# Expert biases of a mixture-of-experts kernel: added at eviction for every token, with the unrouted constant subtracted in the output step

**Profiler page.** One profiled execution on the slowest core, in us unless ns is written; L12 is line 12 of the kernel. 1 busy time (PEld: TensorE's weight loads), 2 busy tenths in 40 slices (PEclk: granted clock), 3 DMA queues, 4 the chain that ended last, 5 costly groups with the idle time before them and its releaser, 6 DMA issues. The chain is left out here.

```text
span 226.4 us, 3882 instructions
## 1 busy us (share of the span) xinstructions
PE 195.7 (86%) x1190; PEld 151.8 (67%) x1190; DVE 153.2 (68%) x464; ACT 104.2 (46%) x283; POOL 61.4 (27%) x100
## 2 busy tenths in 40 slices
PE   0866799698886798998699999999999999999993
PEld 0645476386555476576477697868776788888882
DVE  7488971478893469375965847986999476667441
ACT  2100023916401337633757464978473673484540
POOL 7177020136032000020220044221504054215341
PEclk9995555969996769999799999999999999999999
DMA  6863259103123102000001200110000000000001
GB/s 197 334 203 114 71 187 349 49 1 104 41 53 120 40 22 47 7 3 1 0 1 20 54 0 4 35 35 3 0 23 0 4 0 1 23 3 0 0 3 46
DMA packets 16680, 12.45 MB, mean 55 GB/s; under 512 B 8565, under 2 KB 15957, under 8 KB 16533
## 3 DMA queue, kind: packets, MB, share of 16 engines
q1 hardware_dynamic: 14476, 6.90, 10.7%
q10 hardware_dynamic: 2184, 5.32, 6.7%
HBM read 8.44 MB, written 0.52 MB: 40 GB/s over the span
## 5 line engine op out<-in xcount | busy, mean ns | idle before, releaser
L1121 POOL TENSOR_TENSOR ctok<-ctok,cT 128x256 f32<-128x256 f32 x28 | 20.5, 731 | 37.8 <-DVE cT L1044 36.7
L962 DVE TENSOR_REDUCE mx<-dve_bank 128x2 f32<-128x512 f32 x32 | 20.8, 685 | 14.7 <-PE dve_bank L536 14.6
L814 ACT ACTIVATE hx<-act_bank,we 128x256 f32<-128x256 f32 x32 | 15.3, 477 | 25.6 <-PE act_bank L692 25.5
L765 ACT ACTIVATE pT<-act_bank 128x512 f32<-128x512 f32 x32 | 17.7, 596 | 15.1 <-PE act_bank L552 14.8
L1072 POOL TENSOR_SCALAR veps<-mv 128x2 f32<-128x2 f32 x16 | 3.1, 194 | 75.0 <-DVE mv L896 74.6
L1044 DVE SCALAR_TENSOR_TENSOR cT<-dve_bank,we,hx 128x256 f32<-128x256 f32 x32 | 14.9, 479 | 6.5 <-PE dve_bank L697 6.3
L689 PE MATMUL act_bank<-xw,we 128*128 128x256 f32 x64 | 19.2, 382 | 0.0
L690 PE MATMUL act_bank<-xw,we 128*128 128x256 f32 x64 | 19.0, 379 | 0.0
L697 PE MATMUL dve_bank<-hx,we 128*128 128x256 f32 x64 | 18.4, 387 | 0.3 <-ACT hx L815 0.3
L794 ACT ACTIVATE p<-act_bank,nm 128x256 f32<-128x256 f32 x32 | 14.7, 482 | 5.9 <-DVE nm L988 5.4
L1037 DVE TENSOR_TENSOR xw<-xnT,dve_bank 128x512 f32<-128x512 f32 x16 | 10.8, 679 | 7.2 <-PE dve_bank L682 7.2
(11 more groups left out here) (174 smaller groups left out, 459.2 us busy)
## 6 DMA issues: line engine op xcount, KB each, us to landing
we<-pack_e ACTq DMA_DIRECT2D x1, 1932.0 KB, 11.2
kstack<-parts SPq DMA_DIRECT2D x12, 128.0 KB, 2.3
qstack<-parts SPq DMA_DIRECT2D x12, 128.0 KB, 2.1
w2h<-head_weights SPq DMA_DIRECT2D x16, 96.0 KB, 2.4
cT<-ctx_features SPq DMA_DIRECT2D x4, 256.0 KB, 4.3
ctok<-ctx_tokens ACTq DMA_DIRECT2D x1, 1024.0 KB, 6.5
wb<-pack_b ACTq DMA_DIRECT2D x1, 594.5 KB, 7.6
xs<-x_tokens SPq DMA_DIRECT2D x4, 128.0 KB, 3.4
```

Of the source, the lines that this page charges most:

```text
L765: act.activation(pT1[:, i].rearrange("p c t -> p (c t)"), bank[:], ACT.Exp, scale=HD1 ** -0.5).then_inc(act_done, 1)
L814: act.activation(hx[:, k % EXPERT_BUFS, 0, :], bank[:, 0:T], ACT.Silu, bias=X("b1")[:, i:i + 1])
L962: dve.tensor_reduce(mx[:, b, :, i], bank[:].rearrange("p (t s) -> p t s", t=TT), AX.X, ALU.max).then_inc(dve_done, 1)
L1121: ins = pool.tensor_tensor(yT[:, b % 2, :], yT[:, b % 2, :], prod[:, k % EXPERT_BUFS, :], ALU.add)
```

**Timings so far.**

| what | before |
|---|---|
| median of 3 runs | 229.65 us (228.5 to 229.66) |
| profiled execution | 228.23 us |
| its span in the profile | 226.4 us |
| mean granted clock of TensorE | 0.917 |
| TensorE busy | 195.7 us (86%), 1190 matmuls |
| VectorE busy | 153.2 us (68%) |
| ScalarE busy | 104.2 us (46%) |
| GpSimd busy | 61.4 us (27%) |

**Computes.**

```
# L1_ffn, D = H = 128, E = 8 experts, K = 2 per token
scores = softmax(xt @ gate_w.T)
top_vals, idx = top_k(scores, K)
weights = take_along_axis(scores, idx)
xs = xt[:, None, :] * weights[:, :, None]
y = 0
for e in range(E):
    mask = (idx == e)
    h  = silu(xs @ w1[e].T + b1[e])
    x2 = h @ w2[e].T + b2[e]
    x3 = xs @ w3[e].T + b3[e]
    y += sum(x2 * x3 * mask[:, :, None], axis=1)
z = (silu(xt @ sw1.T) * (xt @ sw2.T)) @ sw3.T
out = x + tanh(g_ffn[1]) * (y + z)
```

**Change tried.** The bias b3 is no longer added by a matmul. ScalarE's eviction of the w3 product adds it for every token, routed or not. For an unrouted token of expert e the sum then holds a constant vector (w2[e] silu(b1[e]) + b2[e]) * b3[e]. This constant is computed once (steps `unrouted` and `unrouted_t`), and `y4` adds it times (routing - 1), by one more matmul per half of the tokens. The routing rows hold m - 1 in place of m. The tile b3s, its load, its preparation on VectorE and its memset go; two smaller tiles are cleared in its place. VectorE's `wide` waits for the whole `up` step two pairs back through the eviction ring's semaphore. ORDER is new, and has 32 filler matmuls where it had 18.

```
@@ ORDER (first lines and last lines)
-stat:0.0 xn:0.0 k:0.0 norm:0.0 q:0.0 v:0.0 stat:1.0 gates:0.0 k:1.0 xn:1.0 v:1.0 norm:1.0+2 plan_a:0.0 s1:0.0 s1:0.1
-s1:0.2 s1:0.3 q:1.0 s1:0.4 s1:0.5 s1:0.6 s1:0.7 max1:0.0+1 stat:2.0 stat:3.0 s1:1.0 plan_b:0.0 plan_c:0.0 s1:1.1
...
-gate:3.0 down:2.3 shared:2.0 down:2.4 up:2.6 shared:3.0 down:2.5 gate_t:3.0 up:2.7 wide:3.0 down:2.6 wide:3.1 down:2.7
-up:3.0 up:3.1 up:3.2 wide:3.2 down:3.0 down:3.1 down:3.2 up:3.3 wide:3.3 up:3.4 up:3.5 down:3.3 down:3.4 up:3.6 up:3.7
-down:3.5 down:3.6 down:3.7 y4:2.0 y4:3.0
+stat:0.0 xn:0.0 k:0.0 norm:0.0 q:0.0 v:0.0 stat:1.0 gates:0.0 k:1.0 xn:1.0 v:1.0+1 norm:1.0+2 plan_a:0.0 s1:0.0
+s1:0.1+1 s1:0.2 s1:0.3 q:1.0 s1:0.4 s1:0.5 plan_b:0.0 s1:0.6 s1:0.7 max1:0.0+1 stat:2.0 s1:1.0+3 stat:3.0 s1:1.1
...
+up:0.5 xn:1.3 scale2:2.2 pt2:2.0+1 up:0.6 scale2:2.3 pt2:2.1 pt2:2.2 down:0.4 down:0.5 pt2:2.3 up:0.7 pv2:2.0 norm:1.3
+pv2:2.1 gate:1.0 down:0.6 qkv2:3.0 y2:2.0 plan_c:3.0 down:0.7 gate_t:1.0+1 stat:2.2 s2:3.0+1 s2:3.1 wide:1.0+1
+wide:1.1 scale2:3.0 y4:0.0 up:1.0 xn:2.2 up:1.1 norm:2.2 scale2:3.1 scale2:3.2 pt2:3.0 pt2:3.1 pt2:3.2+1 scale2:3.3
...
+up:2.3 up:2.4 xn:3.3 norm:3.3 wide:2.3 down:2.2 up:2.5 gate:3.0 down:2.3 down:2.4 shared:2.0 up:2.6 shared:3.0+1
+down:2.5 gate_t:3.0 up:2.7 wide:3.0 down:2.6 wide:3.1 up:3.0 up:3.1 down:2.7 up:3.2 wide:3.2 down:3.0 down:3.1 up:3.3
+down:3.2 wide:3.3 up:3.4 up:3.5 down:3.3 down:3.4 up:3.6 up:3.7 down:3.5 down:3.6 down:3.7 y4:2.0+1 y4:3.0
@@ -675,7 +678,7 @@
                 elif what == "wide":
                     if i == 0:
                         if b == 0:
-                            pe.wait_ge(consts_made, 3)
+                            pe.wait_ge(consts_made, 2)
                         pe.wait_ge(act_done, ACT_AT[("gate_t", b, 0)] + 1)
                     bank = take_dve(nd)
                     for e in range(2):
@@ -687,10 +690,19 @@
                     pe.wait_ge(dve_done, DVE_AT[("wide", b, i // 2)] + 1)
                     xe = xw[:, i // 2 % 2, i % 2, :]
                     pe.matmul(bank[:, 0:T], X("w1")[:, i * D:(i + 1) * D], xe, start=True, stop=True)
-                    pe.matmul(bank[:, T:2 * T], X("w3")[:, i * D:(i + 1) * D], xe, start=True, stop=False
-                              ).then_inc(up_read, 1)
-                    pe.matmul(bank[:, T:2 * T], b3s[:, i, :], gT[:, b, :], start=False, stop=True
+                    pe.matmul(bank[:, T:2 * T], X("w3")[:, i * D:(i + 1) * D], xe, start=True, stop=True
                               ).then_inc(act_full, 1)
+                elif what == "unrouted":
+                    pe.wait_ge(silu_b1_done, 1)
+                    bank = take_dve(nd)
+                    for e in range(E):
+                        mm = pe.matmul(bank[:, e:e + 1], X("w2")[:, e * D:(e + 1) * D], silu_b1[:, e:e + 1],
+                                       start=True, stop=True)
+                    mm.then_inc(dve_full, 1)
+                elif what == "unrouted_t":
+                    pe.wait_ge(unrouted_done, 1)
+                    bank = take_act(na)
+                    pe.transpose(bank[0:GATE_ROWS, 0:P], unrouted_cols[:], ident).then_inc(act_full, 1)
                 elif what == "down":
                     pe.wait_ge(act_done, ACT_AT[("up", b, i)] + 1)
                     bank = take_dve(nd)
@@ -705,11 +717,14 @@
                 elif what == "y4":
                     bank = take_dve(nd)
                     pe.wait_ge(dve_done, DVE_AT[("shared", b, 0)] + 1)
+                    pe.wait_ge(act_done, ACT_AT[("unrouted_t", 0, 0)] + 1)
                     pe.wait_ge(prod_read, E * (b + 1))
                     for t in range(TT):
+                        pe.matmul(bank[:, t * D:(t + 1) * D], gT[:, b, t * P:(t + 1) * P], unrouted[:],
+                                  start=True, stop=False)
                         for c in range(HALVES):
                             pe.matmul(bank[:, t * D:(t + 1) * D], gs[:, b % 2, c, t * P:(t + 1) * P],
-                                      X("sw3")[:, c * D:(c + 1) * D], start=(c == 0), stop=False)
+                                      X("sw3")[:, c * D:(c + 1) * D], start=False, stop=False)
                         mm = pe.matmul(bank[:, t * D:(t + 1) * D], yT[:, b % 2, t * P:(t + 1) * P], ident,
                                        start=False, stop=True)
                     mm.then_inc(dve_full, 1)
@@ -757,7 +772,6 @@
                         act.dma_start(ctok[:], ctx_tok.rearrange("b (t p) d -> p (b t) d", p=P)
                                       ).then_inc(ctok_in, 16)
                         act.dma_start(sel_f, sel_in).then_inc(gate_rows_in, 16)
-                        act.dma_start(b3_f, b3_in).then_inc(gate_rows_in, 16)
                         act.dma_start(we[:], pack_e).then_inc(we_in, 16)
                 elif what == "st1":
                     if b >= 1:
@@ -812,7 +826,14 @@
                     if k >= EXPERT_BUFS:
                         act.wait_ge(dve_done, DVE_AT[expert(k - EXPERT_BUFS)] + 1)
                     act.activation(hx[:, k % EXPERT_BUFS, 0, :], bank[:, 0:T], ACT.Silu, bias=X("b1")[:, i:i + 1])
-                    act.copy(hx[:, k % EXPERT_BUFS, 1, :], bank[:, T:2 * T]).then_inc(act_done, 1)
+                    act.activation(hx[:, k % EXPERT_BUFS, 1, :], bank[:, T:2 * T], ACT.Identity, bias=X("b3")[:, i:i + 1]
+                                   ).then_inc(act_done, 1)
+                elif what == "unrouted":
+                    act.wait_ge(we_in, 16)
+                    act.activation(silu_b1[:], X("b1"), ACT.Silu).then_inc(silu_b1_done, 1)
+                elif what == "unrouted_t":
+                    act.wait_ge(gate_pad, 1)
+                    act.copy(unrouted[0:GATE_ROWS, :], bank[0:GATE_ROWS, 0:P]).then_inc(act_done, 1)
                 elif what == "shared":
                     if b >= 1:
                         act.wait_ge(dve_done, DVE_AT[("shared", b - 1, 0)] + 1)
@@ -837,13 +858,9 @@
             dve.tensor_copy(counts_w[:, 1, :], qkf[:, 0, 0:P])
 
             def make_gate_rows():
-                dve.wait_ge(gate_rows_in, 32)
+                dve.wait_ge(gate_rows_in, 16)
                 dve.wait_ge(gate_pad, 1)
                 dve.tensor_copy(sel[0:GATE_ROWS].rearrange("p e n -> p (e n)"), sel_f).then_inc(consts_made, 1)
-                link(dve.tensor_copy(b3_hi, b3_f))
-                dve.scalar_tensor_tensor(out=b3s[0:GATE_ROWS].rearrange("p e n -> p (e n)"), in0=b3_hi.bitcast(F32),
-                                         scalar=C("alpha")[0:GATE_ROWS, :], in1=b3_f, op0=ALU.mult, op1=ALU.add
-                                         ).then_inc(consts_made, 1)
 
             def split(step, k):
 
@@ -1013,7 +1030,7 @@
                         ins = dve.tensor_scalar(m1[:, b, t, :], iota, gidf[:, b, t, 0:1], None, ALU.is_equal)
                     link(ins)
                     for t in range(TT):
-                        ins = dve.scalar_tensor_tensor(out=gpack[:, b, t, 2 * E:3 * E], in0=iota,
+                        ins = dve.scalar_tensor_tensor(out=m1[:, b, t, :], in0=iota,
                                                        scalar=gidf[:, b, t, 1:2], in1=m1[:, b, t, :],
                                                        op0=ALU.is_equal, op1=ALU.add)
                     link(ins)
@@ -1021,18 +1038,19 @@
                     link(dve.reciprocal(grec[:, b], gsum[:, b]))
                     for t in range(TT):
                         ins = dve.scalar_tensor_tensor(out=wsel[:, b, t, :], in0=gexp[:, b, t, :],
-                                                       scalar=grec[:, b, t:t + 1], in1=gpack[:, b, t, 2 * E:3 * E],
+                                                       scalar=grec[:, b, t:t + 1], in1=m1[:, b, t, :],
                                                        op0=ALU.mult, op1=ALU.mult)
                     link(ins)
                     link(dve.tensor_copy(whi[:, b], wsel[:, b]))
-                    dve.tensor_copy(gpack[:, b, :, 3 * E:4 * E], gpack[:, b, :, 2 * E:3 * E])
+                    for r in (2, 3):
+                        dve.tensor_scalar(gpack[:, b, :, r * E:(r + 1) * E], m1[:, b], -1.0, None, ALU.add)
                     dve.tensor_copy(gpack[:, b, :, 0:E], whi[:, b].bitcast(F32))
                     dve.tensor_tensor(gpack[:, b, :, E:2 * E], wsel[:, b], whi[:, b].bitcast(F32), ALU.subtract
                                       ).then_inc(gpack_done, 1)
                 elif what == "wide":
                     pair = b * E // 2 + i
                     if pair >= 2:
-                        dve.wait_ge(up_read, 2 * pair - 2)
+                        dve.wait_ge(act_full, ACT_AT[("up", (2 * pair - 3) // E, (2 * pair - 3) % E)] + 1)
                     dve.wait_ge(act_done, ACT_AT[("norm", b, 3)] + 1)
                     dve.tensor_tensor(xw[:, i % 2], xnT[3][:, b % 2, :].unsqueeze(1).to_broadcast([P, 2, T]),
```

(31 more changed lines are left out.)

58 lines of the change are left out of this document (33 added, 25 removed).

**Estimate beforehand.** TensorE was taken to bound the kernel from about 130 us; +4.2 against -3.8 us there, perhaps 1 us shorter through waits, and about 0.5 us from the early order gave 228.2 us, range 224.3 to 231.3 us.

**Outcome.** New time over old: 0.965, so faster.

The changed kernel took 223.87 us (median of 4 runs, 220.23 to 225.68), the kernel before 229.35 us beside it (4 runs, 228.5 to 229.66); the ratio is 0.965, 95% interval 0.956 to 0.974. The ratio is taken over the undisturbed executions, of the changed kernel the two of 220.23 and 222.16 us, and so is not the quotient of the medians (0.976). The kernel before has no run under 228.5 us here, but beside the experiments, on two chips, it ranged from 224.1 to 229.6 us with mean granted clocks of 0.939 to 0.910. So an execution's clock has to be read beside its time, and 0.965 likely shows the gain too large: against the medians there (226.82 and 229.23 us) the changed kernel's 223.87 us is only 1.3% and 2.3% less.

A forecast was written before the change was run, and what follows sets the result against it.

The forecast's parts named there:

- the last 100 us or so in which TensorE is busy: From about 130 us on: terms of +4.2 against -3.8 us, about even, perhaps 1 us shorter as some work falls into waits.
- the early part: Early, where TensorE waits at a low clock: ten extra fillers can raise it, the new order saves another 0.5 us or so.
- the price of the constant: On TensorE: sixteen one-column instructions and a transpose, estimated at 0.1 us each, add 1.7 us.
- TensorE bounds the kernel from 130 us on: TensorE is busy 19.69 of 20 us between 190 and 210 us, so work removed there should come off the time.
- The price of a bias matmul: In each `up` step on TensorE: 0.12 us, not its displayed 0.47 us; removing all 32 saves 3.8 us.
- The eight correction matmuls: In `y4` on TensorE: eight small added matmuls, estimated at 0.1 us each, 0.8 us together.
- The four fillers added in that part: In TensorE's busy part: about four of fourteen more fillers, at 0.43 us each, add 1.7 us.
- ScalarE's longer eviction is hidden: ScalarE's second eviction grows from 368 to about 475 ns, 3.4 us over 32, hidden except 0.1 us at the end.
- The fillers and the constant cost their full price while the early clock stays low: Strongest way to slower: busy-part fillers and the new order's waits cost fully, giving 231.5 us; slower had chance 0.23.

**Why the sign was right and the size too small.**

The main cause of the outcome is the new order of the steps together with its fillers, in the half of the kernel ahead of the experts, and not the bias change, which as placed costs time. With the bias added by matmuls as before and only the order and fillers new, the kernel took 221.9 us (219.8 to 222.9), where the kernel before took 229.2 us (224.2 to 229.6) on the same chip; the full change, measured apart from it, took 223.9 us (220.2 to 225.7). With the bias change alone, in the old order, it took 230.3 us (228.3 to 234.1). The prediction said 228.2 us with a range down to 224.3 us; the direction was right, the gain was 5.5 us by the medians where 1.4 was forecast. Part of the 5.5 us is the clock of the four executions of the kernel before beside it (228.5 to 229.7 us); by the lowest times on record, 220.2 against 224.1 us, the gain is 3.9 us. The direction was in part luck: the part that was to give most of the gain, the last 100 us or so in which TensorE is busy, was forecast 1 us shorter and came out 4.4 us longer (101.3 against 96.9 us from the y2 step of batch 1 on), and the whole gain came from ahead of it.

The step that failed is the early part, where ten more fillers were said to be able to raise the clock, at no price in the sum, and the new order to save half a microsecond. In its place the profiled executions show 10.7 us less. The second step that failed is the price of the constant, 1.7 us, where they show 4.3 us and 1.1 us more for its transpose.

- **TensorE bounds the kernel from 130 us on, so work taken off it comes off the time.** Right as a reading, but what was taken off came back by other terms. The price of a bias matmul, 0.12 us, was right: in the changed kernel an `up` repeats every 0.86 us instead of 0.98:

```profile
210.00 0.59 PE L692 MATMUL act_bank<-xw,we 128*128 128x256 f32 x2
...
210.86 0.59 PE L692 MATMUL act_bank<-xw,we 128*128 128x256 f32 x2
```

  The marks y1 to y4 are the residual steps that end the four layers of a batch. From the y1 step of batch 3 to the last y4 the kernel with the bias matmuls took 91.1 us and the changed one 90.0 us in the same order. So 1.0 us is left of the 3.5 us for the 29 bias matmuls in this part. The eight correction matmuls take 0.9 us of it, 0.11 us each, and a wait of 1.12 us ahead of the constant's transpose, for a bank that ScalarE still reads, takes 1.1 us; about half a microsecond stays unplaced. In the old order nothing was left: 90.7 us with the bias change against 90.0 us, with a wait of 2.33 us at the same exponentials. The four fillers added in that part cost 0.9 to 1.0 us with all else in it equal (90.0 against 90.9 us in the old order, 90.1 against 91.1 us in the new), against the 1.7 us I had put down for them.

- **The constant costs about 1.7 us of TensorE.** Too small. It was priced as busy time of 16 short matmuls and a transpose, 0.1 us each; the matmuls take 2 us. Ahead of them TensorE waits 1.03 us for ScalarE's silu, which stands behind the evictions of two experts, and the clock then falls to half until about 126.5 us. The stretch with the constant took 11.3 us where the same order without it took 7.0 us: 4.3 us, more than the whole 3.8 us that the 32 matmuls could have given back. In the old order, where the clock held, it was 2.7 us (9.6 against 6.9). With the last part, from the y1 step of batch 3 on, the bias change costs 3.3 us in the new order and 3.4 us in the old. That the changed kernel's span is still no longer than that of the old bias in the same order (220.2 and 220.5 us) is luck of two executions: the other one lost 3.5 us to a drop of its clock, long ahead of the experts.
- **Ten extra fillers ahead of the experts can raise the clock, and the order can save half a microsecond.** This is the term that failed: the mechanism was named, the clock got no term in the sum and the order 0.5 us, with no price worked out from a row for either. The stretches up to the y2 step of batch 1 shrank by 10.7 us (126.7 to 116.0 us). These are differences of one execution each, and that of the kernel before was 4 us longer than its shortest, so they hold what its clock did that time too. Three parts: 3.7 us ahead of the first y1 step, where the clock reached full at 31 us instead of 38 and did not fall back between 44 and 50; 5.1 us between y1 of batch 1 and y2 of batch 0, where it stayed full instead of falling to 0.74 of full from 66 to 86 us; 2.6 us between y1 of batch 2 and y2 of batch 1, where a wait of 1.8 us for VectorE's softmax was filled with other work, which is about half of it; the other half is a drop of the clock behind that wait. Small losses of 0.7 us between them make the sum.
- **The order does part of it alone, the fillers nothing.** With 18 fillers, six of them at new places, the new order took 224.7 us against 226.8 us (ratio 0.979, 0.968 to 0.991). With 32 fillers the old order took 227.7 us against 226.8 us (ratio 1.006, 1.001 to 1.011). With both it was 221.9 us, on another chip; the lowest times are 222.1 us without the 14 fillers and 219.8 us with them. In the old order the fillers also kept the clock full from 66 to 86 us and saved 4.4 us there, but they delayed other work and lost 3.4 us of it elsewhere.
- **ScalarE's longer eviction is hidden.** Right so far as the rows go: the eviction with the bias takes 467 ns where the copy took 368, ScalarE's busy time grew by 2.9 us, and no wait of TensorE of a microsecond or more in the last 90 us is for such an eviction; the one it has for ScalarE is for a softmax exponential.
- **The fillers and the constant cost their full price while the early clock stays low.** This was the strongest way to slower. The constant cost more than its full price and the four late fillers 1.0 of 1.7 us, but the early clock rose, to 0.73 between 20 and 40 us from 0.54. The time it gave, 231.5 us, also lay outside the stated range, which ends at 231.3.

On the clock, the rows show a TensorE that falls from 2.4 to 1.2 GHz behind waits (after a wait of 1.80 us at 108 to 110 us in the kernel before, after one of 1.03 us and thin work of 2 us at the constant in the changed one) and comes back in steady work. It does not fall each time: with the new bias in the old order the clock held behind a wait of 1.80 us at the same step, and behind one of 1.02 us at the constant. The Trainium skill, page "TensorE: Matmul & The Clock Gate", Part 1, says that "the default state is throttled, and activity releases the throttle". By that rule, the traces agree from 20 us on: all eight profiled kernels were at the half clock between 20 and 30 us (0.50 or 0.51), and the two whose TensorE was busiest there (8.4 and 9.5 of 10 us, against 6.3 to 8.1 in the six others) reached full by 32 us, the others at 38 us or later. The start does not settle it: the granted clock reads 1.00 for the first 16 us of the kernel before, with no matmul in the first 6.3 us, while its first four instructions of 256 columns took 2.05 us and the next four of the same line, at 11.60 us, took 1.03 us. The same section says that how many matmuls run at the lower clock at a kernel's start varies from run to run; here the whole run varies, with mean clocks of 0.931 to 0.975 and times of 225.7 to 220.2 us for the one changed kernel.

Open: how the first 3.7 us divide between order and fillers. Without six of the fillers the changed kernel lost 1.4 us of them, without fourteen and with the old bias it was 3.1 us behind it, and neither run holds all else equal. Whether the 14 fillers help in the new order rests on medians from two chips. Also open is what sets the clock in a single execution: the old bias in the new order had all the fillers and still a drop between 66 and 78 us. A place for the constant and its transpose where TensorE does not wait for them was not tried.

**What to carry to other kernels.**

When a change arrives with a new order, price the two apart; the small algebraic gain is easy to sum, and the order may move more. Read the clock row before the busy share: a stretch at half clock with waits in it is where order and fillers can gain, and a filler pays only where it holds the clock and does not itself delay the chain. A one-off computation put into the list of a busy engine costs the wait for its input and for a free bank, and it can cost the clock after it, not only its busy time. When two versions come out equal, compare them stretch by stretch: a drop of the clock in one can hide what the other lost. And take the time of the old version from more than one set of runs where its clock varies.

**What the runs showed that I had not expected.**

The kernel before, unchanged, took anything between 224.1 and 229.7 us, at mean granted clocks between 0.939 and 0.910. Without six fillers TensorE was at half clock until 42 instead of 31 us, and by 50 us into the kernel only 1.4 us were lost. Sixteen products with a single column held TensorE for 2.05 us, 0.13 us each: their 16 loads of 128 by 128 weights alone were busy for 2.10 us. The transpose of the constant, one matmul of 0.27 us, brought a wait of 1.1 us in one order and 2.3 us in the other, as it takes a bank from a ring of four.
